# Two graph-attention layers: block maximum taken in the instruction that adds scores and adjacency

**Trace summary.** How to read it: one execution, slowest core, us unless ns; L and a number is a source line. 1 busy time by engine, 2 the same in 40 slices (tenths; PEclk the granted TensorE clock), 3 DMA queues, 4 the chain that set the end, 5 groups by cost and what they waited for, 6 DMA issues and landing times.

```text
span 1725.3 us, 25036 instructions
## 1 busy us (share of the span) xinstructions
PE 1632.9 (95%) x7817; PEld 741.9 (43%) x7817; DVE 1189.5 (69%) x2509; ACT 425.0 (25%) x942; POOL 182.2 (11%) x197
## 2 busy tenths in 40 slices
PE   6899999999999999999999999999999999999932
PEld 3334444444444444444444444444444444444410
DVE  4988597766777777777777777777777777777422
ACT  2233322222222222222222222222222222222200
POOL 1333300000000000000000000000000000000161
PEclk9999999999999999999999999999999999999966
DMA  6455445555555555555555555555555555553569
GB/s 231 104 134 165 128 136 132 121 117 122 122 125 126 121 124 120 122 123 127 122 122 127 128 128 128 128 128 128 128 122 123 123 126 127 120 122 81 141 181 191
DMA packets 412032, 225.11 MB, mean 130 GB/s; under 512 B 345696, under 2 KB 345696, under 8 KB 411872
## 3 DMA queue, kind: packets, MB, share of 16 engines
q1 hardware_dynamic: 405216, 207.96, 50.4%
q0 software_dynamic: 6784, 16.78, 4.4%
HBM read 107.22 MB, written 33.56 MB: 82 GB/s over the span
## 4 chain that ended last, share of the span: by engine, by line
PE 85%; DVE 7%; issue 3%; POOL 2%; DMA 1%; ACT 0%; SPq 0%; POOLq 0%; DVEq 0%; ACTq 0%
PE bank L1005 84%; POOL ht L522 1%; DVE rows L697 1%; DVE h1t L709 1%; DVE ht L994 1%; DVE stats L686 1%; DVE rows L702 1%; DMA h1t<-h1s 1%; DVE ci L869 0%; DVE cm L866 0%; DVE rows L871 0%; POOL rstd L480 0%; PE bank L1018 0%; DVE wijf L759 0%; PE bank L1155 0%
## 5 line engine op out<-in xcount | busy, mean ns | idle before, releaser
L1005 PE MATMUL bank<-v,work 128*128 128x512 f16 x3072 | 693.9, 379 | 4.6 <-DMA work<-gmat 3.7
L1005 PE MATMUL bank<-ht,tb 128*128 128x512 f16 x3072 | 693.3, 379 | 0.0
L1005 PEld LDWEIGHTS bank<-v,work 128*128 128x128 f16 x3072 | 300.1, 98 | 367.6 <-DMA work<-gmat 5.9
L1005 PEld LDWEIGHTS bank<-ht,tb 128*128 128x128 f16 x3072 | 298.1, 98 | 355.6
L871 DVE SCALAR_TENSOR_TENSOR rows<-bank,r_all,rows 128x512 f32<-128x512 f32 x256 | 189.1, 739 | 205.7 <-PE bank L1005 205.7
L608 ACT ACTIVATE rows<-rows,shift 128x512 f32<-128x512 f32 x256 | 181.5, 709 | 415.7 <-DVE shift L879 415.7
L874 DVE TENSOR_REDUCE bmax<-rows 128x1 f32<-128x512 f32 x256 | 175.6, 686 | 8.9
L827 DVE SCALAR_TENSOR_TENSOR gmat<-rows,gmat 128x512 f16<-128x512 f32 x256 | 175.6, 686 | 5.8 <-ACT gmat L624 5.8
L866 DVE MAX8 cm<-rows 128x8 f32<-128x512 f32 x256 | 175.9, 687 | 0.2 <-DVE r_all L822 0.2
L869 DVE FIND_INDEX8 ci<-cm,rows 128x8 uint32<-128x512 f32 x256 | 175.2, 684 | 0.0
L624 ACT ACTIVATE gmat<-rows 128x512 f16<-128x512 f32 x256 | 154.8, 616 | 12.2 <-DMA work<-gmat 9.1
(11 more groups left out here) (96 smaller groups left out, 695.7 us busy)
## 6 DMA issues: line engine op xcount, KB each, us to landing
rows<-in_adj_dram SPq DMA_DIRECT2D x256, 256.0 KB, 3.1
rows<-in_x_dram SPq DMA_DIRECT2D x8, 1024.0 KB, 6.1
tt_scratch<-rows SPq DMA_DIRECT2D x8, 1024.0 KB, 5.0
tb<-tt_scratch SPq DMA_DIRECT2D x32, 256.0 KB, 2.7
xt<-in_x_dram SPq DMA_DIRECT2D x32, 256.0 KB, 3.0
out_dram<-x SPq DMA_DIRECT2D x32, 256.0 KB, 3.3
out_dram<-ht POOLq DMA_DIRECT2D x8, 1024.0 KB, 19.5
wh_scratch<-whs SPq DMA_DIRECT2D x31, 256.0 KB, 3.3
```

What stands on the lines that cost most here:

```text
L1005: ins = nc.tensor.matmul(dst, a, b, start=first and n == 0 and m == 0, stop=last and n == len(cs) - 1 and m == 2)
```

**Timings so far.**

| | before |
|---|---|
| median of 3 runs | 1730.13 us (1729.29 to 1730.58) |
| profiled execution, span | 1725.3 us |
| TensorE matmul busy | 1632.9 us (95%) |
| VectorE busy | 1189.5 us (69%) |
| ScalarE busy | 425.0 us (25%) |
| GpSimd busy | 182.2 us (11%) |
| the chain that ended last, by engine | PE 85%, DVE 7%, issue 3%, POOL 2%, DMA 1% |

**Computes.**

```python
# x: (4096, 512), adj: (4096, 4096), all f32
h = relu(layernorm(x))
q = h @ Wq + bq;  k = h @ Wk + bk;  v = h @ Wv + bv
a = q @ k.T / sqrt(512) + adj + adj          # adj counts twice
x = x + softmax(a, axis=-1) @ v              # layer 0

h = relu(layernorm(x))
wh = (h @ weight).reshape(4096, 8, 64)
e = leaky_relu((wh*linear_i).sum(2)[:, None] + (wh*linear_j).sum(2)[None], 0.2)
e = e + ((1.0 - adj) * -1e10)[:, :, None]
x = x + einsum('ijh,jhf->ihf', softmax(e, axis=1), wh)   # layer 1
```

**Modification.** The addition and the block's maximum become one instruction, `tensor_tensor_reduce`, which writes the sum of scores and adjacency in place and the maximum along the block to `bmax`. The row constant is no longer added to every element. It is added once to the row's maximum, and it enters the bias: `shift` becomes (r - (rmax + r)) * 2, which is minus twice the maximum of what the exponential is now given. The wait of VectorE for its own addition moves from each block to the end of the row, and an event is counted ahead of the fused instruction (`alone`).

```diff
+LOWEST = -3.0e38
...
                         nc.vector.max_index(ci[:, g], cm[:, g], s)
                         dve.wait_ge(qk_done, NB * tq.t + g + 1)
-                        nc.vector.scalar_tensor_tensor(s, qk_ps[g % 4][:, :], r_all[:, ds(tq.t, 1)], s,
-                                                       ALU.add, ALU.add).then_inc(s_done, 1)
-                        dve.wait_ge(s_done, NB * tq.t + g + 1)
-                        link(nc.vector.reduce_max(bmax[:, g:g + 1], s, AX.X))
+                        alone()
+                        nc.vector.tensor_tensor_reduce(s, qk_ps[g % 4][:, :], s, 1.0, LOWEST, ALU.add, ALU.max,
+                                                       bmax[:, g:g + 1]).then_inc(s_done, 1)
                         if g == NB - 1:
-                            settle()
+
+                            r = r_all[:, ds(tq.t, 1)]
+                            dve.wait_ge(s_done, NB * (tq.t + 1))
                             link(nc.vector.reduce_max(rmax[:, :], bmax[:, :], AX.X))
                             settle()
-                            nc.vector.tensor_scalar(shift[:, tq.par:tq.par + 1], rmax[:, :], -2.0, None,
-                                                    op0=ALU.mult).then_inc(shift_ok, 1)
+                            link(nc.vector.tensor_scalar(rmax[:, :], rmax[:, :], r, None, op0=ALU.add))
+                            settle()
+                            nc.vector.tensor_scalar(shift[:, tq.par:tq.par + 1], r, rmax[:, :], 2.0,
+                                                    op0=ALU.subtract, op1=ALU.mult).then_inc(shift_ok, 1)
...
-            per_step = 4 + 2 * NB + 1 + 8
+            per_step = 4 + NB + 2 + 8
```

**Forecast.** TensorE was taken to bound the kernel from 392 to 1608 us, leaving gains only in two earlier waits: 2.14 + 0.61 = 2.75 us, so 1730.1 - 2.75 = 1727.4 us, range 1725.8 to 1729.8.

**Outcome.** Run time stayed within half a per cent, down by 0.27%.

| | before | after |
|---|---|---|
| median of 9 runs | 1729.29 us (1726.97 to 1730.58) | 1724.51 us (1723.69 to 1724.99) |
| ratio | | 0.9973, 95% interval 0.9963 to 0.9982 |
| span of the profiled execution | 1725.3 us | 1723.0 us |
| VectorE busy | 1189.5 us | 1029.7 us |
| TensorE matmul busy | 1632.9 us | 1632.0 us |

The kernel is 4.8 us faster by the medians; by the ratio and its interval it is 3.1 to 6.4 us. The forecast was 1727.4 us and started from 1730.13 us, the median of the first three executions; the median of all nine is 1729.29 us, so 0.8 us of the distance between forecast and measurement is the starting point.

A forecast was written before the change was run, and what follows sets the result against it.

The forecast's parts named there:

- The steady stage: From 392 to 1608 us: TensorE is the limit, so about 150 us less VectorE busy time give nothing.
- the second place: First wait for the normalised row's transpose, before 390.20 us: three shorter VectorE passes remove it, 0.61 us.
- The first tile: First row, at the start: VectorE lags behind the scores; with a pass less it keeps up, removing TensorE's 2.14 us wait.
- the sum: Whole kernel: 2.14 us before 246.37 plus 0.61 us before 390.20 give 2.75 us, from 1730.1 to 1727.4 us.
- it could be slower: Loop steps: at 3.0 us per fused operation VectorE would need 45.4 us against 44.4, about 1760 us; chance of slower 0.07.

**Why the prediction missed.**

The forecast was 1727.4 us, 2.75 us faster, with a range down to 1725.8; the kernel took 1724.51, 4.8 us faster than the 1729.29 of before. The main cause of the measured outcome is one wait of TensorE, of 2.15 us, ahead of the first product with v: in the first row tile VectorE needed 2.88 us for a block of scores that TensorE makes in 2.59, so everything behind the last block came late. The wait went away, worth 2.3 us, and with it went a stretch at half clock behind it, which had cost another 1.7 us in three of the four profiles with this wait.

**The steady stage gives nothing: right.** The forecast held that TensorE is the limit from 392 to 1608 us. VectorE's busy time fell from 1189.5 to 1029.7 us, and from 392 to 1608 us TensorE was busy for all 1216.00 us in both kernels. With the old operations back in the first four of 32 tiles alone the kernel took 1728.12 us (ratio 0.9995), with the fused instruction in these four alone 1725.66 (0.9980). What the loop gives beyond that is the second place, told below, in its first turn at 390 us.

**The first tile is where VectorE holds TensorE up: right, and its size nearly.** The additions came every 2.88 us before and come every 2.59 us now, at TensorE's pace. The last addition of the tile starts 21.07 us after the first score matmul (237.21 - 216.14) and not 22.98 (238.55 - 215.57), so 1.91 us earlier where 2.1 were forecast. The forecast took the whole idle time of 2.14 us; from the first score matmul to the first product it was 30.80 us and is 28.49, so 2.31 us. The recorded idle time is short by some 0.16 us, since it starts at the modelled end of a matmul that lasts 379 ns while the next can start after 216.

**What was left out: the clock behind the wait.** This is the step that failed: the sum counted the wait at 2.14 us and put the matmuls behind it at no gain, 1.7 us too little. The profile at hand shows a granted clock of 1.00 behind the wait, and one profile was taken as the typical execution. It was a quick one: the other runs' times are 1.8 us above their spans, which puts its 1725.3 us at about 1727.1, an estimate, against the median of 1730.1 that the forecast started from. A second profile of the same kernel shows 0.57 from 246 to 250 us, and the twelve matmuls of the first product take 4.45 us instead of 2.75, 1.7 us more; TensorE had stood for 2.16 us before them, after 28.65 us without a gap. Of the four profiles that have this wait in full, three have the low clock (0.57, 0.63 and 0.74 over the 4 us) and one has not; of the four in which the wait is gone or filled, none has it. The mean granted clock of all executions agrees: by kernel it is 0.9802 to 0.9806 with the wait and 0.9812 to 0.9819 where it is gone or filled, and 1.7 us lost in 1727 are 0.0010. With the old operations in the first tile alone the kernel took 1728.45 us and lost 2.30 us in the wait and 1.70 behind it. With the old operations everywhere but eight more matmuls in the wait, the product started as late as before, at full clock, and the kernel took 1725.79 us; part of that gain of 3.4 us came from other places and is not explained. What decides whether the clock falls in an execution was not found.

The granted clock shows the two levels, 2.4 GHz with a matmul every 0.216 us and 1.2 GHz with one every 0.43. The Trainium skill, page "TensorE: Matmul & The Clock Gate", section "Wait — 56ns, not 53.3ns?", gives 215.7 and 426.7 ns for these two at 512 columns; the traces agree. The same page of the Trainium skill, section "What's actually happening", says that the gate follows how busy the engine has been and that the same kernel can differ from run to run; the three profiles with and the one without the fall, at the same wait of 2.1 to 2.2 us, agree with this.

**The second place: right in direction, and less firm.** The 0.61 us wait before the first layer-1 product of the loop was taken to go with three passes of 0.69 us less on VectorE. It did, and it was worth 0.76 us: the kernel with the fused instruction in the first four tiles only has the wait (0.58 us), the one with it in the loop only has not. But the kernel that only filled the first wait, with all old operations, has 0.27 us of it left in its profile and not 0.76, so the place does not stand as firmly as the first.

**The sum.** 2.31 for the wait, 1.70 for the clock and 0.76 for the second place are 4.77 us, against 4.78 measured by the medians; with the clock counted in three executions of four it is 4.35, and the measurement's interval (3.1 to 6.4 us) holds both. That the first comes within 0.01 us is luck: each term is read from single profiles. The forecast had the first and the third term, as 2.14 and 0.61. It also started from 1730.1 us, the median of three executions, where nine give 1729.29: that is 0.8 of the 2.9 us between 1727.4 and 1724.51, and the terms of the sum are the other 2.0.

**That it could be slower: rightly given little (0.07).** The fused operation costs 763 ns with its read of the maximum (0.8 us was assumed), far from the 3.0 us that it would have taken to bind the loop.

**It was not the instruction as such.** With the separate addition and maximum everywhere, and TensorE taking one block of scores more before the first product, the kernel took 1725.49 us (ratio 0.9979, against 1729.16 us of the kernel before measured beside it).

**What to carry to other kernels.**

Where one engine is busy without a gap for 1216 us, 135 us less work on another in that time (725.44 for 860.62) are worth nothing there; look for the steps at the start, in which the pipeline has only half of its work and the other engine sets the pace. Price a wait of TensorE with the clock behind it, by reading the granted clock in the microseconds after the wait, and in more than one profile, since the fall comes in some executions only. Not every wait has this price: in all eight profiles waits of 1.5 to 1.9 us near 1620 us left the twelve matmuls behind them at 2.76 or 2.77 us. Such a wait can also be filled by the order of the work, which here gained 3.7 us by the medians (1729.16 and 1725.49) without touching the slow engine.

**What the runs showed that was not expected.**

After 28.65 us of dense matmuls and a wait of 2.15 us the clock fell to half in three profiles of four, and twelve matmuls then took up to 4.45 us. The fall came after TensorE had resumed: with the old operations in the first tile alone, where it resumed at 246.91 us, the granted clock was still 1.00 from 246.9 to 247.9. The first profile of before is the odd one elsewhere too: from 69 to 73 us its granted clock is 1.00, where the seven others have 0.57 to 0.72. Its first score matmul, at 215.57 us, is no earlier for that.

The 681 ns of the fused instruction are less than the 739 ns of the addition that it replaces, which had a row constant as a third operand; with the 82 ns of the read it comes out 24 ns above.

The subtraction that makes the low part of the exponentials (L827 before, L811 after, two inputs in SBUF) rose from 686 to 756 ns in the mean, though it is the same instruction: the median is 685, but the longest take 1755 ns. The timeline of the kernel after shows one with GpSimd's addition beside it, and a later one without:

```profile
474.58 1.27 POOL L499 TENSOR_TENSOR xt<-xt,bvb 128x512 f32<-128x512 f32 x1 [15.42 <-DMA xt<-in_x_dram]
474.72 1.67 DVE L811 SCALAR_TENSOR_TENSOR gmat<-rows,gmat 128x512 f16<-128x512 f32 x1
482.88 0.68 DVE L811 SCALAR_TENSOR_TENSOR gmat<-rows,gmat 128x512 f16<-128x512 f32 x1
```

VectorE's instruction starts 0.14 us after GpSimd's, ends about 0.54 us after it, and takes 1.67 us instead of 0.68. The Trainium skill, page "GPSIMD Engine Reference", in its table of specifications, says that GpSimd shares its SBUF interfaces with VectorE, with contention when a VectorE instruction has two SBUF inputs; the row agrees. All 23 long ones after (over 0.8 us) overlap this addition of GpSimd and start behind it; together they are 18.5 us above 0.685 us each. In the kernel before there is one such. There the two overlap 25 times more, with VectorE's instruction 0.28 to 0.65 us ahead, and it stays at 0.7 us. So the change moved VectorE's instruction from ahead of GpSimd's to behind it. The 18 us of busy time (193.5 against 175.6) cost nothing of the span that shows, since VectorE has idle time to spare; no run took it apart.

The start before the first score matmul moved between 213.61 and 216.14 us over eight profiles, as much as the wait itself; a difference between two spans of single profiles is not read without it.
